# An expert layer that begins with the later tokens of each batch, rearranged projections of the sparse attention, and a mask added by TensorE in the dense attention

### Which function is being tuned?

```python
h = tokenizer(x); h = concatenate([h, txt], axis=1)
h = h + attn0(layernorm(h), edge_index, ...)   # 8 heads, ends in layernorm * gamma + beta
h = h + ffn0(layernorm(h), ...)                # 16 experts, top 2, relu, layernorm * gamma + beta
h = h + attn1(layernorm(h), ...)               # one head, softmax over the query axis
h = h + ffn1(layernorm(h), ...)                # 8 experts, top 2, gelu

def attn0(x, edge_index, ...):                 # a query attends to itself and to edge_index keys
    scores = where(mask, q @ k.T * scale, -inf)
    return layernorm(softmax(scores) @ v @ Wo + bo + x) * gamma + beta

def attn1(x, Wq, Wk, Wv):
    mask = triu(ones((n, n)), k=1)
    s = (q @ k.T - (1.0 - mask) * 1e10) * scale
    return softmax(s, axis=1) @ v              # axis 1: the queries
```

### What was edited?

The near tokens' normalisations move from the end of the sparse attention into expert layer 0, as 14 steps between the first experts, and the barrier between the two stages goes; groups 1, 2, 4 and 5, which hold only far tiles, come before group 0. GpSimd adds the last beta to far tokens in the sparse attention, VectorE to near tokens in the near norm. In the projections ScalarE scales all 25 tiles of batch 0, 13 of which VectorE scaled, in portions between its copies; GpSimd starts with batch 1 at once, and VectorE does the memsets that GpSimd did. The table of edges is compared in the step that adds its last part (three table steps, ahead of chunks 5, 9 and 13, for four ahead of chunks 11 to 14), and the mask is scaled by the identity matrix that it is multiplied with. In the dense attention TensorE adds the mask of the first key tile to the scores with further matmuls, in place of VectorE's additions into another buffer.

```diff
+        def near_norm(e, ch, step):
+            y, h = near_rows(Y), near_rows(H)
+            k, part = divmod(step, NEAR_STEPS // 2)
+            src, m, st = (Y, H)[k], near_mom[k], near_st
+            if part == 0:
+                if k == 0:
+                    e.wait_ge(ln_beta, B)
+                for b in range(B):
+                    for t in range(NEAR_T):
+                        last = e.bn_stats(st[:, b * NEAR_T + t, :], src[:, b * TPB + t, :])
+                ch.link(last)
+            elif part == 1:
...
+                e.tensor_scalar(m[:, 3, :], m[:, 2, :], 1.0 / D, LN_EPS, ALU.mult, ALU.add).then_inc(n_var, 1)
+            elif part == 2:
+                e.wait_ge(n_std, 2 + k + 1)
+                ch.link(e.reciprocal(m[:, 3, :], m[:, 3, :]))
+                ch.link(e.scalar_tensor_tensor(out=m[:, 4, :], in0=m[:, 0, :], scalar=-0.5, in1=m[:, 3, :],
+                                               op0=ALU.mult, op1=ALU.mult))
+            elif part == 3:
+                ch.link(e.tensor_tensor(y, (y, h)[k], near_over_d(k, 3), ALU.mult))
+            elif part == 4:
+                shifted = e.tensor_tensor(y, y, near_over_d(k, 4), ALU.add)
+                if k == 0:
+                    ch.link(shifted)
+                else:
+                    shifted.then_inc(S["near_normed"], 1)
+            elif part == 5:
+                if k == 0:
+                    ch.link(e.tensor_tensor(y, y, near_over_t(0), ALU.mult))
+                else:
+                    ch.link(e.tensor_tensor(h, h, near_over_t(3), ALU.add))
+            elif k == 0:
+                ch.link(e.tensor_tensor(h, h, y, ALU.add))
+        def near_deviation(e, k):
+            v = near_mom[k][:, 3, :]
+            e.wait_ge(n_var, B + k + 1)
+            e.activation(v, v, ACT.Sqrt).then_inc(n_std, 1)
...
+            ORDER = list(range(NSUP))
+            if norms:
+                early = [g for g in ORDER[:-1] if all(t % TPB >= NEAR_T for t in range(g * SUP, (g + 1) * SUP))][:LATE_GROUPS]
+                ORDER = early + [g for g in ORDER if g not in early]
...
-                return min(SUP, T - s * SUP) // 2
+                return min(SUP, T - ORDER[s] * SUP) // 2
             def tiles(t, s):
-                return t[:, s * SUP:s * SUP + 2 * pairs(s), :]
+                return t[:, ORDER[s] * SUP:ORDER[s] * SUP + 2 * pairs(s), :]
...
+                    else:
+                        first, last = ORDER[s] * SUP, ORDER[s] * SUP + 2 * pairs(s) - 1
+                        e.wait_ge(S["far_normed"], last // TPB + 1)
+                        if first % TPB < NEAR_T or last // TPB > first // TPB:
+                            e.wait_ge(S["near_normed"], 1)
                     for j in range(pairs(s)):
                         mm = e.transpose(side[:, j * P:(j + 1) * P],
-                                         Y[:, s * SUP + 2 * j:s * SUP + 2 * j + 2, :].rearrange("p a d -> p (a d)"), ident[:, :])
+                                         tiles(Y, s)[:, 2 * j:2 * j + 2, :].rearrange("p a d -> p (a d)"), ident[:, :])
                     mm.then_inc(S["turned"], 1)
...
+                            if live(s) and s * E + x - NEAR_AT in NEAR_AT_STEPS:
+                                near_norm(e, near_ch, NEAR_AT_STEPS.index(s * E + x - NEAR_AT))
                         else:
...
-                if norms:
-                    for b in range(B):
-                        e.tensor_tensor(rows_of(H, b), rows_of(H, b), over_t(3), ALU.add).then_inc(S["beta"], 1)
...
-        EDGES_AT = 10
+        EDGES_AT = (5, 9, 13)
...
             b, t, n = CHUNKS[c]
             if b > 0:
                 e.wait_ge(G["y_pool"], 2 * b)
-            elif t + n <= ACT_TILES:
+            else:
                 e.wait_ge(G["y_act"], t + n)
...
-                e.memset(vx[b][:, :, :, DH:DH + 1], 1.0).then_inc(G["vx_set"], 1)
-            e.wait_ge(G["y_dve"], DVE_TILES)
             for b in range(1, B):
                 e.wait_ge(n_set, 1 if b < B - 1 else 2)
                 e.tensor_tensor(rows_of(Y, b), rows_of(H, b), fac_over_d(0, b), ALU.mult).then_inc(G["y_pool"], 1)
...
                         ch.link(e.tensor_tensor(y, y, gb[:, 0, :].unsqueeze(1).broadcast_to([P, FAR_T, D]), ALU.mult))
                         e.tensor_tensor(h, h, y, ALU.add).then_inc(ln_added, 1)
+                    else:
+                        shifted.then_inc(S["far_normed"], 1)
+                        e.tensor_tensor(h, h, over_t(3, FAR_T), ALU.add).then_inc(S["beta"], 1)
+            e.wait_ge(G["s_ready"], NU0)
...
             e.wait_ge(n_set, 1)
-            for t in range(ACT_TILES):
-                e.activation(Y[:, t, :], H[:, t, :], ACT.Identity, bias=n_fac[:, 1, t:t + 1], scale=n_fac[:, 0, t:t + 1]
-                             ).then_inc(G["y_act"], 1)
+            def scale_tiles(c):
+                b, t, n = CHUNKS[c]
+                for i in range(t, t + n):
+                    e.activation(Y[:, i, :], H[:, i, :], ACT.Identity, bias=n_fac[:, 1, i:i + 1], scale=n_fac[:, 0, i:i + 1]
+                                 ).then_inc(G["y_act"], 1)
+            scale_tiles(0)
+            scale_tiles(1)
...
+                if c + 2 < PER_BATCH:
+                    scale_tiles(c + 2)
...
                 total = cells[0][:, :, :]
-                if k < WAYS:
-                    e.wait_ge(cells_loaded[k - 1], 16)
-                    e.wait_ge(cells_loaded[k], 16)
-                    if k >= 2:
-                        e.wait_ge(cells_added, k - 1)
+                e.wait_ge(cells_loaded[k - 1], 16)
+                e.wait_ge(cells_loaded[k], 16)
+                if k >= 2:
+                    e.wait_ge(cells_added, k - 1)
+                if k < WAYS - 1:
                     e.tensor_tensor(total, total, cells[k][:, :, :], ALU.add).then_inc(cells_added, 1)
                 else:
-                    e.wait_ge(cells_added, WAYS - 1)
-                    e.tensor_scalar(mask0[:, :, :], total, 0.5, MASKED, ALU.is_lt, ALU.mult).then_inc(mask_thresholded, 1)
+                    e.scalar_tensor_tensor(out=mask0[:, :, :], in0=cells[k][:, :, :], scalar=-1.0, in1=total,
+                                           op0=ALU.mult, op1=ALU.is_equal).then_inc(mask_thresholded, 1)
             e.wait_ge(n_set, 1)
-            for t in range(ACT_TILES, TPB):
-                e.tensor_scalar(Y[:, t, :], H[:, t, :], n_fac[:, 0, t:t + 1], n_fac[:, 1, t:t + 1], ALU.mult, ALU.add
-                                ).then_inc(G["y_dve"], 1)
+            for b in range(B):
+                e.memset(vx[b][:, :, :, :], 0.0).then_inc(G["vx_set"], 1)
+                e.wait_ge(G["vx_set"], 2 * b + 1)
+                e.memset(vx[b][:, :, :, DH:DH + 1], 1.0).then_inc(G["vx_set"], 1)
             n0_factors(e, Chain(e, n_dve, tok_links), B - 1, B, 2)
             for c in range(NCHUNK):
                 b, t, n = CHUNKS[c]
-                if 1 <= c - EDGES_AT <= WAYS:
-                    edges(c - EDGES_AT)
+                if c in EDGES_AT:
+                    edges(EDGES_AT.index(c) + 1)
...
-            y, h = near_rows(Y), near_rows(H)
             e.wait_ge(G["w_added"], B)
-            e.wait_ge(ln_beta, B)
...
-            stage_end(e, 3)
+        def far_done_gpsimd(e):
+            e.sem_inc(S["far_normed"], B)
+            for b in range(B):
+                e.tensor_tensor(far_rows(H, b), far_rows(H, b), over_t(3, FAR_T), ALU.add).then_inc(S["beta"], 1)
...
+        later0, past_keys, all_queries = mask0[:, 0, 0:P], mask0[0:1, 1, 0:P], mask0[0:1, 2, :]
...
             e.memset(laterf[0:1, :], MASK_ALL).then_inc(Z["set"], 1)
+            e.memset(all_queries, 1.0).then_inc(Z["set"], 1)
+            e.wait_ge(Z["set"], 8)
...
-                                      start=True, stop=not diag, skip_group_check=True)
+                                      start=True, stop=not diag and j > 0, skip_group_check=True)
+                if j == 0:
+                    for h in range(2):
+                        own = P if s == 0 and h == 0 else 0
+                        if own:
+                            e.matmul(score_bank(u)[:, h, 0:own], ident_bf[:, :], later0, start=False, stop=True, skip_group_check=True)
+                        if ws[h]:
+                            mm = e.matmul(score_bank(u)[:, h, own:ws[h]], past_keys, all_queries[:, 0:ws[h] - own],
+                                          start=False, stop=True, skip_group_check=True)
                 if diagonal(j, s):
...
                 e.wait_ge(Z["s_ready"], u + 1)
                 src = region(score_bank(u), j, s)
-                if j == 0:
-                    if u >= R:
-                        e.wait_ge(Z["attended"], u - R + 1)
-                    p = region(prb[u % R], j, s)
-                    if s == 0:
-                        masked.mark(e.tensor_tensor(p[:, 0, 0:P], src[:, 0, 0:P], laterf[:, :], ALU.add))
```

(112 more changed lines are left out.)

60 lines of the change are left out of this document (24 added, 36 removed).

### What does the profiler show before the change?

One profiled execution on the slowest core, in us unless ns is written; L12 is line 12 of the kernel. 1 busy time (PEld: TensorE's weight loads), 2 busy tenths in 40 slices (PEclk: granted clock), 3 DMA queues, 4 the chain that ended last, 5 costly groups with the idle time before them and its releaser, 6 DMA issues. The chain is left out here.

```text
span 1746.6 us, 24722 instructions
## 1 busy us (share of the span) xinstructions
PE 1513.5 (87%) x8256; PEld 667.8 (38%) x8256; DVE 1198.3 (69%) x2539; ACT 1025.7 (59%) x1762; POOL 756.5 (43%) x777
## 2 busy tenths in 40 slices
PE   0999975988846999999999689989999899599998
PEld 0666655544522333333333343323333233233333
DVE  4466678878755677777777455656666666588885
ACT  1444444766723587777777335545555455688875
POOL 2666772656204556656656102111121111355555
PEclk9999988999977999999999789999999999799999
DMA  9544020000004755565555000000000000365665
GB/s 233 105 79 79 2 94 4 1 1 1 1 2 102 155 135 124 123 135 127 131 127 118 1 1 0 1 1 1 1 1 1 1 1 1 80 129 112 142 131 120
DMA packets 92181, 113.65 MB, mean 65 GB/s; under 512 B 42809, under 2 KB 48657, under 8 KB 90769
## 3 DMA queue, kind: packets, MB, share of 16 engines
q1 hardware_dynamic: 84664, 107.14, 28.7%
q10 hardware_dynamic: 3288, 4.80, 0.9%
q0 software_dynamic: 4096, 0.07, 0.2%
HBM read 92.92 MB, written 8.78 MB: 58 GB/s over the span
## 5 line engine op out<-in xcount | busy, mean ns | idle before, releaser
L1266 POOL TENSOR_TENSOR f_total<-f_total,f_term 128x512 f32<-128x512 f32 (+1 forms) x286 | 360.5, 1261 | 289.9 <-DVE f_term L1238 274.7
L1091 ACT ACTIVATE f_hid<-bank,bias 128x1024 f32<-128x1024 f32 (+1 forms) x312 | 326.1, 1075 | 87.1 <-PE bank L940 84.9
L940 PE MATMUL bank<-f_XT,f_w 64*128 64x512 f32 (+1 forms) x1248 | 313.2, 613 | 13.4 <-ACT f_hid L1091 13.3
L2384 DVE TENSOR_REDUCE a_nm<-bank 128x1 f32<-128x1024 f32 (+5 forms) x204 | 206.0, 1023 | 138.9 <-PE bank L2210 76.3
L2297 ACT ACTIVATE a_prb<-bank,a_nm 128x1024 f32<-128x1024 f32 (+5 forms) x204 | 194.5, 954 | 169.6 <-DVE a_nm L2384 168.8
L952 PE MATMUL bank<-f_hid,f_w 128*64 128x512 f32 (+1 forms) x1248 | 291.9, 588 | 0.2 <-DVE f_term L1238 0.2
L1238 DVE SCALAR_TENSOR_TENSOR f_term<-bank,bias,f_wb 128x512 f32<-128x512 f32 (+1 forms) x286 | 205.8, 725 | 109.3 <-PE bank L952 95.6
L2210 PE MATMUL bank<-a_QT,a_KT 64*128 64x512 f32 (+4 forms) x848 | 211.6, 572 | 40.9 <-ACT a_prb L2297 38.8
L2148 POOL TENSOR_SCALAR a_vs<-Y,a_fc,a_tot 128x64 f32<-128x64 f32 x192 | 72.6, 393 | 324.4 <-DVE a_tot L2350 318.2
L2232 PE MATMUL bank<-a_prb,a_vs 128*64 128x512 f32 (+4 forms) x848 | 182.4, 537 | 0.9 <-POOL a_vs L2148 0.9
L940 PEld LDWEIGHTS bank<-f_XT,f_w 64*128 64x128 f32 x1248 | 104.5, 187 | 159.0 <-ACT f_hid L1091 77.9
(11 more groups left out here) (291 smaller groups left out, 2136.1 us busy)
## 6 DMA issues: line engine op xcount, KB each, us to landing
f_wb<-f_gates_dram SPq DMA_DIRECT2D x156, 512.0 KB, 6.8
edge_cells_dram<-blank ACTq DMA_DIRECT2D x4, 1024.0 KB, 10.0
img_row<-img_col SPq DMA_DIRECT2D x4, 841.0 KB, 12.4
img_col<-img_col SPq DMA_DIRECT2D x4, 840.8 KB, 8.9
img_row<-img_col SPq DMA_DIRECT2D x4, 826.5 KB, 15.5
img_col<-in_x_dram SPq DMA_DIRECT2D x4, 784.0 KB, 8.4
edge_cells<-edge_cells_dram SPq DMA_DIRECT2D x3, 1024.0 KB, 8.2
out_dram<-H SPq DMA_DIRECT2D x9, 256.0 KB, 10.2
```

Source lines behind the costliest of these rows:

```text
L940: mm = e.matmul(hidden_bank[n % 2][:, h, 0:w], w1[h * D:(h + 1) * D, x, :], XT[h * D:(h + 1) * D, s * BANK:s * BANK + w], start=True, stop ...
L1091: e.activation(hid[n % HR][:, :, 0:w], hidden_bank[n % 2][:, :, 0:w], func, bias=bcol(name + "_b1", x)).then_inc(S["act_done"], 1)
L1266: e.tensor_tensor(total[s % 2][:, 0:w], total[s % 2][:, 0:w], term[k % TR][:, 0:w], ALU.add).then_inc(S["summed"], 1)
L2384: e.tensor_reduce(nm[t % RT][:, s:s + 1], src, axes, ALU.max, negate=True).then_inc(Z["max_ready"], 1)
```

### How long did it take before?

| | us |
| --- | --- |
| time, median of 3 | 1752.67 (1749.87 to 1753.97) |
| the profiled execution: its time, its span | 1748.35, 1746.6 |
| TensorE matmul busy | 1513.5 (87%) |
| VectorE busy | 1198.3 (69%) |
| ScalarE busy | 1025.7 (59%) |
| GpSimd busy | 756.5 (43%) |
| projections of the sparse attention begin, first scores | 249.7, 306.5 |
| last addition of the sparse attention ends, first transpose of the expert layer | 502.9, 521.5 |
| first weighted expert output | 552.5 |
| dense attention: first scores | 1034.2 |

### Did it help?

Run time went down by 1.4%.

The changed kernel takes 1727.55 us (median; 1726.73 to 1729.95) beside 1753.32 us for the kernel before: a ratio of 0.9856, 95% interval 0.9839 to 0.9873. It is 25.8 us faster; 1716 was forecast, and 1727.55 lies inside 1702 to 1732. The profiled executions have spans of 1725.7 and 1746.6 us, 20.9 us apart, so the traces show a little less than the medians.

The account below looks back on a forecast made before the run. The prediction took chains between stages, not any single engine, to bound the stretches that change. Its terms, 27 - 3 + 7 + 6 = 37 us, gave 1716 us from 1752.67, with a range of 1702 to 1732.

Parts of the forecast that it names:

- the charge of 3 us: Expert layer: the near norm's 15 us on VectorE return between the first experts, mostly in its waits, costing 3 us.
- The forecast's slow end: First expert groups, projections, dense attention: held output banks, extra ScalarE tiles and added matmuls cost over 37 us, 1758 us; slower 0.03.
- The gap between the stages: Sparse attention to expert layer: far tokens first and no meeting of all engines remove about 18.6 us of waiting.
- The beta additions: First gating chain: without GpSimd's 14.19 us of additions beside it, three slow operations give back about 8.5 us.
- The projections: Sparse attention's projections: GpSimd begins 4.5 us sooner, table sums crowd less, ScalarE takes 4.4 us more; net gain 7 us.
- The dense mask: Dense attention: about 17 us of masking leaves VectorE for 32 short matmuls on the fuller TensorE; gain about 6 us.

### Why was the prediction right in its direction and 11.6 us too low in its time?

The change made the kernel 25.8 us faster, from 1753.32 to 1727.55 us, and the forecast was 37. Three parts of about equal size made the gain, each shown by putting it back alone: GpSimd's beta additions off the first gating (1736.83 us with them back there), the dense mask on TensorE (1736.22 us with VectorE's masking back), and the projections (1735.77 us with the old ones). The fourth and largest part, the near norm moved into the expert layer, gave nothing as it was built: with it back ahead of the layer the kernel took 1727.96 us. The gap between the stages is 15.4 us shorter with the move, and the first group of experts 16.6 us longer, mostly by the place of two square roots; with these two later the kernel took 1717.99 us, so that the same move is then worth 10.0 us.

**The step that failed** is the charge of 3 us for the near norm between the experts. It measured 16.6 us: the first group of 16 experts took 48.7 us, from one transpose of the gates on TensorE to the next, and 32.1 before. The argument was that VectorE waits over 2 us in every pair of experts and so has room. It has, but the norm also needs two square roots from ScalarE, and their place was not looked at. ScalarE runs some two experts ahead of VectorE, reached each root before the variance, and stood still for 4.9 and 9.3 us; TensorE then lacked hidden activations for 4.6 and 8.0 us, and right behind each wait its granted clock was 0.50 of full speed, the lower of its levels of 1.2 and 2.4 GHz (0.89 in the mean of the group, for 1.00 before), which made the matmuls 4.0 us longer. The forecast's slow end had the near norm hold TensorE's output banks; what TensorE waited for was its input, the hidden activations. With the roots three experts later, and the VectorE steps behind them two, the kernel took 1717.99 us and the group 38.6, which shows that most of the 16.6 us came from where the roots stand. The "PSUM — Partial Sum Buffer" page of the Trainium skill, section "Engine vs sequencer instructions", says that ScalarE's queue is strictly first in, first out. The trace agrees: no hidden activation passed the waiting root from 526.8 to 531.7 us. Of the remaining 6.5 us, 4.3 stayed in the trace when the second pass was moved five experts on, into the next group, and the time did not change by more than can be told (1717.38 us); the group it left shrank to 34.1 us and the one it entered grew to 35.4 from 33.1. That VectorE's crowded gating causes it is argued from waits of 1.7 and 2.4 us there, not shown; ScalarE's further table loads, 1.28 us each, are as possible.

**The gap between the stages** was put at 18.6 us, all of it to go. It fell from 18.6 to 4.0 us, 14.6 us. The barrier was counted with it, but it was worth next to nothing: from the end of the operation that TensorE waits for to its first transpose it is 3.2 us with the barrier, and 4.0 us without it, both in the changed kernel and with the near norm put back ahead of the layer (3.8 to 4.3 us in the other runs). What fills that time (the profile calls it issue) stays open; the way from one stage to the next leads past a branch of the program that is not taken, but no run took that branch away.

**The beta additions** of GpSimd, beside the first gating, were put at 8.5 us (the three slowed operations alone come to 8.8), which holds: 8.9 us in the trace (31.0 us from the first transpose to the first weighted output, then 22.2) and 9.3 us with them put back. With them back, three VectorE operations of 0.29 us took 2.7 to 3.0 us again. The "SBUF — State Buffer" page of the Trainium skill, section "SBUF: two separate sides", says that GpSimd and a VectorE operation with two SBUF inputs take turns at a shared pair of ports, each for a whole instruction. The trace agrees: in that gating only operations with two tiles as inputs were held, and each until an addition of 3.0 us ended.

**The projections** were put at 7 us net. The first scores came 8.7 us sooner in the trace, and the old projections cost 8.2 us. Both mechanisms are seen in the trace: GpSimd's earlier start took one of two 3.24 us conversions out, and the table sums no longer held the mask back. The run put both back at once, so their shares rest on the trace alone: counted from the start of the projections, VectorE is done with the keys of batch 0 4.0 us sooner (20.4 us for 24.4), and the first scores come 9.6 us sooner. Of the 8.7 us, 2.2 are gone by the end of the attention, where TensorE is busy 2.3 us longer with the same 1080 rows of matmuls, at a granted clock of 0.92 for 0.93. From the first scores to the last addition it took 196.4 us before and 198.5 after, and 197.7 with the old projections put back, so that most of this loss is not theirs; its cause stays open.

**The dense mask** was put at 6 us: 7.7 us in the trace, 8.7 us with VectorE's masking back. VectorE lost 16.7 us of work and TensorE gained 6.3, so that about half of the 16.7 us reached the end. That the work moves to the fuller engine of the stretch (TensorE, busy 411 of 469 us) was in the forecast; its charge was only a little too high.

The sum in the traces: 9.6 (projections) - 2.2 (attention) + 14.6 (gap) + 8.9 (gating) - 16.6 (first group) + 7.7 (dense attention) - 0.9 (a later start of the projections) = 21.1, for 20.9 between the spans.

### What carries over to other kernels?

When work is spread between the steps of a pipeline, it is not enough that the engine that does most of it has room: every engine that it crosses waits in the order of its own program, and an engine that runs ahead of the others must meet the dependent step that many places later, or it stands still and takes the full engine with it. A small VectorE operation with two tiles as inputs on the only path is cheap (0.29 us here) until GpSimd does long additions beside it (2.7 to 3.0 us then), so such additions are moved to a stretch where the path has no such operations. A barrier's cost is read from the time with and without it, not from the wait that carries its name.

### What was not expected?

Taking the barrier away between two stages did not shorten the time that they need to change over: 3.2 us with it, 4.0 us without it. And the largest single move of the change was worth 0.4 us on the whole kernel, while placing two square roots later, which are busy for 0.2 us each, with the VectorE steps that depend on them, was worth 9.6 us.
